# Gate stage of a graph-network kernel: the sigmoid written to SBUF and multiplied there, its fold issued in one run, GpSimd's adds in halves

## The chip, the cores and the metric

The kernel runs on one core of a Trainium2 chip. The metric is the device time of one execution in microseconds. TensorE (PE in the profile) does the matrix products, VectorE (DVE), ScalarE (ACT) and GpSimd (POOL) the elementwise work, and SyncE (SP) issues the DMAs. Semaphores order the engines; each engine works through its own queue in order.

## The reference

The program is a stack of eight layers over 256 graph nodes of 768 features, in float32. Only the first, an RGCN with a query gate, is touched. Its gate runs twice (here with B = 8 graphs, N = 32 nodes each, L = 64 queries, F = 768):

```python
def _gate(h, q, Wg, bg, Wq, bq):
    h3 = h.reshape(B, N, F)
    hg = jnp.einsum('bnf,gf->bng', h3, Wg[:, :F])
    qg = jnp.einsum('blf,gf->blg', q, Wg[:, F:]) + bg
    attn = jax.nn.sigmoid(hg[:, :, None, :] + qg[:, None, :, :])
    qi = jnp.einsum('bnlf,blf->bnf', attn, q)
    alpha = jax.nn.sigmoid(jnp.einsum('bnf,gf->bng', h3, Wq[:, :F]) + jnp.einsum('bnf,gf->bng', qi, Wq[:, F:]) + bq)
    return (alpha * jnp.tanh(qi) + (1.0 - alpha) * h3).reshape(B * N, F)
```

The costly part is `attn` and `qi`: 8 x 32 x 64 x 768 sigmoids (12.6 million), each multiplied by a query element and summed over the 64 queries.

## The kernel before

One gate treats the 768 features in 24 chunks of 32 (CH = 24). The 128 partitions hold 4 groups of 32 features (LA = 4 quarters of the queries), and a chunk has 8 graphs x 16 queries x 32 nodes = 4096 columns, in 4 groups of 1024 columns (GROUP = 4; one group is two graphs). There are two gates, so 48 chunks and 192 groups. Four chunks share one feature block of 128 (index k or K).

The order of work for one group g of chunk c, with u = g % 4:

- **TensorE, `sums(g)`** (line 649): two products that add node row and query row for each pair, into one of three pairs of PSUM banks (`pair_banks`). From the fourth group on it first waits for `gate_prod` of group g - 3, since VectorE reads that pair of banks last.
- **ScalarE** (line 1268): the sigmoid, PSUM to the same place in PSUM, with a bias per partition. Between groups it also writes node rows for the next feature block (`node_rows`, line 1243, 8 in four chunks), copies partial sums out (line 1255, one in two chunks) and takes finished blocks (line 1259, one in four chunks).
- **VectorE** (line 1542): multiplies by the query element, PSUM and `q_re` (SBUF) to `prod(c)` (SBUF). `prod` has two buffers, by the parity of c. VectorE waits for `gate_fold` of chunk c - 2 before it writes the first group of chunk c.
- **GpSimd** (line 432): once all four products of a chunk are there, it adds rows 12 to 15 of the 16 query rows to rows 0 to 3, over all 8 graphs at once (128 x 1024). Ahead of each add it writes query rows for the next feature block (`query_rows`, line 416, 6, 5, 5 and 0 instructions in four chunks; 192 in all), reading `q_nat` and `mask` from SBUF.
- **TensorE, `fold(c, piece)`** (line 662): three pieces of four products each (rows 4 to 7, rows 8 to 11, rows 0 to 3) that sum over partitions and queries in PSUM bank 2. The pieces are placed between the sums: piece 0 of chunk c - 1 after group 2, piece 1 after group 3, piece 2 after group 0 of the next chunk. Only piece 2 waits for GpSimd's add. `join` (line 675) adds the partial sums, once in two chunks.

Behind the last chunk TensorE goes on with the last fold, then with the products of the gate's weights (line 514). The order is written out by hand; nothing plans it. DMAs of the weights run on SyncE's queue into a ring of four slots and are not bound to the gate, apart from its three weight units.

The later attention layers matter only for two lines: line 439 (GpSimd, `att(gi)` times `cN`, both SBUF) and line 1594 (VectorE, `stt(sf, sf, 0.2, sf, ...)`, both inputs in SBUF).

Of the kernel before, what the change touches and what calls it, by code (L numbers as in the profile page):

```python
# [25 lines left out]
ALU = mybir.AluOpType  # L26
ACT = mybir.ActivationFunctionType
# [6 lines left out]
N = 256  # L34
NH = N // P
# [6 lines left out]
B, NB, L = 8, 32, 64  # L42
# [16 lines left out]
LA = 4  # L59
LQ = L // LA  # L60
CH = D // NB
GROUP = B // 2
# [64 lines left out]
def build(nc, weights, small, edges, xin, qT, rows8, row1, out):  # L127
    ctx = ExitStack()
    with ctx:
        sems = {}  # L130

        def sem(name):
            if name not in sems:
                sems[name] = ctx.enter_context(nc.semaphore(name))
            return sems[name]
# [175 lines left out]
        def prod(c):  # L311
            return view(scratch, (c % 2) * B * LQ * NB, B, LQ, NB)


        def pair_banks(g):
            return (0, 4, 6)[g % 3]

        def pair(u):

            return u // 2, u % 2  # L320
# [51 lines left out]
        def _(g):  # L372
# [50 lines left out]
            for gate in range(2):  # L423
                for c in range(CH):
                    K = KD * gate + c // 4
                    if CH * gate + c:
                        g.wait_ge(sem("gate_add"), CH * gate + c)
                    if K + 1 < 2 * KD:
                        query_rows(K + 1, (range(0, 6), range(6, 11), range(11, 16), range(0))[c % 4])
                        g.wait_ge(sem("gate_rows"), 16 * (K + 1) + (6, 11, 16, 16)[c % 4])  # L430
                    g.wait_ge(sem("gate_prod"), CH * GROUP * gate + (c + 1) * GROUP)
                    g.tensor_tensor(prod(c)[:, :, 0:4, :], prod(c)[:, :, 0:4, :], prod(c)[:, :, 12:16, :], ALU.add  # L432
                                    ).then_inc(sem("gate_add"), 1)


            def gat(n):
# [62 lines left out]
        def _(pe):  # L499
# [122 lines left out]
            def gate(r, u0):  # L622
                pe.wait_ge(sem("hT_ready"), r + 1)
                arrived(u0)
                w = unit(u0)
                for j in range(2):
                    for h in range(NH):
                        for k in range(KD):
                            last = mm(ps[:, (6, 2)[j] + h, 0:HD], hT[:, k, h * P:(h + 1) * P],  # L629
                                      w[:, k * D + j * HD:k * D + (j + 1) * HD], start=k == 0, stop=k == KD - 1)  # L630
                    if j == 0:
                        last.then_inc(sem("hg_done"), 1)
                used(u0, last)
                if r == 0:
                    pe.wait_ge(sem("stack_set"), 6 + 8)


                def sums(g):
                    c, u = g // GROUP, g % GROUP
                    k, f = c // 4, slice((c % 4) * P, (c % 4 + 1) * P)  # L640
                    h, e = pair(u)
                    if g % (4 * GROUP) == 0:
                        pe.wait_ge(sem("gate_rows"), 16 * (KD * r + k + 1))
                        pe.wait_ge(sem("gate_nodes"), 8 * (KD * r + k + 1))
                    if g >= 3:
                        pe.wait_ge(sem("gate_prod"), CH * GROUP * r + g - 2)
                    for t in range(2):
                        rows = slice(t * 64, (t + 1) * 64)
                        last = mm(ps[:, pair_banks(g) + t, :], g_in[rows, k % 2, h, e, f],  # L649
                                  sel[rows, e, :, :], start=True, stop=True)  # L650
                    last.then_inc(sem("gate_sum"), 1)

                def fold(c, piece):
                    if piece == 0:
                        pe.wait_ge(sem("gate_prod"), CH * GROUP * r + (c + 1) * GROUP)
                        pe.wait_ge(sem("hg_ready"), 2 * r + 2)
                        if c % 2 == 0 and 12 * r + c // 2:
                            pe.wait_ge(sem("part_ready"), 12 * r + c // 2)
                    if piece == 2:
                        pe.wait_ge(sem("gate_add"), CH * r + c + 1)  # L660
                    for t in range(LA):
                        last = mm(ps[t * NB:(t + 1) * NB, 2, (c % 2) * N:(c % 2 + 1) * N], stack[:, :],  # L662
                                  prod(c)[:, :, (4, 8, 0)[piece] + t, :], start=piece == 0, stop=piece == 2,
                                  skip_group_check=True)
                    if piece == 2:
                        last.then_inc(sem("gate_fold"), 1)


                def join(m):
                    pe.wait_ge(sem("part_ready"), 12 * r + m + 1)  # L670
                    if m % 2 == 0 and KD * r + m // 2:
                        pe.wait_ge(sem("qi_ready"), KD * r + m // 2)
                    for i in range(2):
                        j = (2 * m + i) % 4
                        last = mm(ps[j * NB:(j + 1) * NB, 3, (m // 2 % 2) * N:(m // 2 % 2 + 1) * N], stack[:, :],
                                  part[:, m % 2, i * N:(i + 1) * N], start=True, stop=True, skip_group_check=True)
                    last.then_inc(sem("gate_join"), 1)

                for g in range(CH * GROUP):
                    c, u = g // GROUP, g % GROUP  # L680
                    sums(g)
                    if u == 0 and c >= 2:
                        fold(c - 2, 2)
                    if u == 2 and c >= 1:
                        fold(c - 1, 0)
                    if u == 3 and c >= 1:
                        fold(c - 1, 1)
                    if u == 3 and c >= 3 and c % 2:
                        join((c - 3) // 2)
                fold(CH - 2, 2)  # L690
                for piece in range(3):
                    fold(CH - 1, piece)
                product_T(u0 + 1, 4, hT, True, False)
                join(CH // 2 - 1)
                pe.wait_ge(sem("qi_ready"), KD * (r + 1))
                product_T(u0 + 2, 4, qiT, False, True)


                if r:
                    pe.wait_ge(sem("alpha_ready"), 2 * (r + 1))  # L700
                for k in range(KD):
                    if k % 3 == 0:
                        pe.wait_ge(sem("hn_ready"), 2 * r + k // 3 + 1)
                    for h in range(NH):
                        last = nc.tensor.transpose(ps[:, 4 * r + 2 * h + k // 3, (k % 3) * P:(k % 3 + 1) * P],
                                                   hT[:, k, h * P:(h + 1) * P], ident[:, :])
                last.then_inc(sem("hn_nat"), 1)
# [483 lines left out]
        def _(act):  # L1191
# [36 lines left out]
            for r in range(2):  # L1228
# [34 lines left out]
                for c in range(CH):  # L1263
                    for u in range(GROUP):
                        g = c * GROUP + u
                        act.wait_ge(sem("gate_sum"), CH * GROUP * r + g + 1)
                        b = pair_banks(g)
                        A(ps[:, b:b + 2, :], ps[:, b:b + 2, :], ACT.Sigmoid, bias=bgr[:, c % 4, c // 4:c // 4 + 1]  # L1268
                          ).then_inc(sem("gate_sig"), 1)
                        if u and c % 4 < 3 and c // 4 + 1 < KD:  # L1270
                            node_rows(c // 4 + 1, range(8)[3 * (c % 4) + u - 1:3 * (c % 4) + u])
                        if u == 0 and c >= 3 and c % 2:
                            take_part((c - 3) // 2)
                        if u == 0 and c >= 6 and c % 4 == 2:
                            take_qi((c - 6) // 4)
# [164 lines left out]
        def _(v):  # L1440
# [84 lines left out]
            for r in range(2):  # L1525
# [5 lines left out]
                if r == 0:  # L1531
                    v.wait_ge(sem("late_in"), 32 + 256 + 256)
                for c in range(CH):
                    if c >= 2:
                        v.wait_ge(sem("gate_fold"), CH * r + c - 1)
                    for u in range(GROUP):
                        g = c * GROUP + u
                        h, e = pair(u)
                        bs = slice(4 * h + e, 4 * h + e + 3, 2)
                        b = pair_banks(g)  # L1540
                        v.wait_ge(sem("gate_sig"), CH * GROUP * r + g + 1)
                        tt(prod(c)[:, bs, :, :], ps[:, b:b + 2, :].rearrange("p a (i n) -> p a i n", n=NB),  # L1542
                           q_re[:, c % 4, c // 4, :].rearrange("p (b i) -> p b i", b=B)[:, bs, :].unsqueeze(3).to_broadcast([P, 2, LQ, NB]), ALU.mult
                           ).then_inc(sem("gate_prod"), 1)

# [366 lines left out]
```

## Time and profile before

| | |
|---|---|
| median of 3 runs | 2755.37 us (2751.09 to 2764.58) |
| profiled execution, its own time | 2768.17 us |
| its span, first to last instruction | 2766.6 us |
| mean granted TensorE clock | 0.885 |
| busy: PE, DVE, ACT, POOL | 2185.2, 523.2, 533.6, 280.2 us |
| gate 1, first sigmoid to the end of the last add | 166.5 to 319.4 us |
| gate 2, first sigmoid to last add | about 458.8 to 611.7 us |

In the strip of 40 slices a slice is 69 us; the two gates are slices 3 to 5 and 7 to 9. A row of grouped instructions reads: line, engine, operation, output and inputs by name, count, then busy time and mean duration, then the idle time in front of it and who ended it. A row of the timeline has start and length in us; where several instructions are merged, "x5" counts them and the length is that of all.

### The profile page before, as it was taken

The page shows a single profiled execution, that of the slowest core. Times are in us where ns is not written, and L with a number is a line of the kernel's source. Part 1 is how long each engine was busy: PE and PEld are TensorE (multiplying, and loading weights), DVE is VectorE, ACT ScalarE, POOL GpSimd, SP SyncE. Part 2 cuts the span into 40 slices and gives each one's busy share as a digit, 9 for nine tenths or more (in the row PEclk, how much of TensorE's full clock was granted, in tenths as well). Part 3 has the DMA queues.
Part 4 walks back from the last instruction along what each step waited for, and adds up shares of the span by engine and source line. Part 5 has one row for each costly group of instructions (what it writes and reads, how often), then busy time and mean ns, then how long its engine had stood idle before and what let it go on. Part 6 is the DMA issues. An engine that isn't in the chain of part 4 may idle for free.

```text
span 2766.6 us, 34023 instructions
## 1 busy us (share of the span) xinstructions
PE 2185.2 (79%) x14542; PEld 1282.9 (46%) x14544; DVE 523.2 (19%) x875; ACT 533.6 (19%) x935; POOL 280.2 (10%) x334
## 2 busy tenths in 40 slices
PE   9999999997686665666955655666679999999967
PEld 5832475235562222223622222222466777777743
DVE  6047402762640000000000000000520000000021
ACT  1078514961310000000000000000211111111100
POOL 2137502740100000000000000000100000000000
PEclk9999999998787778778988787778869999999979
DMA  6510022002019999999899899999303777777713
GB/s 184 153 69 1 35 97 108 1 1 103 1 69 402 414 415 417 417 427 419 332 410 422 366 415 422 418 428 425 144 35 144 293 284 288 288 283 293 287 60 148
DMA packets 80305, 686.07 MB, mean 248 GB/s; under 512 B 42953, under 2 KB 42953, under 8 KB 43346
## 3 DMA queue, kind: packets, MB, share of 16 engines
q1 hardware_dynamic: 80210, 684.67, 61.7%
q8 instruction: 77, 1.26, 0.2%
q14 instruction: 18, 0.15, 0.0%
HBM read 683.86 MB, written 0.79 MB: 247 GB/s over the span
## 4 chain that ended last, share of the span: by engine, by line
PE 53%; DMA 26%; ACT 8%; DVE 6%; issue 5%; SPq 1%; POOL 0%; DVEq 0%; POOLq 0%; ACTq 0%
DMA ring<-in_weights 26%; PE ps L1068 9%; PE ps L1046 9%; PE ps L514 7%; PE ps L884 5%; ACT ps L1268 4%; PE ps L895 4%; PE ps L649 3%; PE ps L825 2%; ACT gate_in L1243 2%; PE ps L526 1%; PE ps L629 1%; PE ps L558 1%; PE ps L662 1%; PE ps L835 1%
## 5 line engine op out<-in xcount | busy, mean ns | idle before, releaser
L884 PE MATMUL ps<-ring,scratch 128*32 128x256 f32 x4608 | 376.1, 476 | 284.3 <-DMA ring<-in_weights 282.0
L884 PEld LDWEIGHTS ps<-ring,scratch 128*32 128x32 f32 x4608 | 161.4, 133 | 496.5 <-DMA ring<-in_weights 354.1
L1068 PEld LDWEIGHTS ps<-scratch,ring 128*128 128x128 f32 x2304 | 286.2, 192 | 50.0 <-issue 1.6
L1068 PE MATMUL ps<-scratch,ring 128*128 (+1 forms) x2304 | 287.0, 275 | 0.8 <-issue 0.8
L1046 PE MATMUL ps<-ring,scratch 128*128 128x384 f32 x768 | 278.3, 487 | 0.0
L1542 DVE TENSOR_TENSOR scratch<-ps,qTs 128x1024 f32<-128x1024 f32 x192 | 232.0, 1223 | 204.4 <-ACT ps L1268 202.4
L649 PE MATMUL ps<-sel,gate_in 64*128 64x512 f32 x768 | 211.1, 636 | 10.6 <-DVE scratch L1542 8.2
L895 PE MATMUL ps<-ring,scratch 128*32 128x384 f32 x1536 | 188.9, 622 | 35.2 <-ACT scratch L1352 35.2
L1665 DVE TENSOR_TENSOR scratch<-scratch,ps 128x128 f32<-128x128 f32 x96 | 27.7, 288 | 978.7 <-ACT scratch L1350 978.7
L1268 ACT ACTIVATE ps<-ps,bgr 128x1024 f32<-128x1024 f32 x192 | 205.2, 1083 | 29.7 <-PE ps L649 28.1
L1350 ACT ACTIVATE scratch<-ps 128x128 f32<-128x128 f32 x96 | 26.6, 277 | 822.5 <-PE ps L884 822.5
L1046 PEld LDWEIGHTS ps<-ring,scratch 128*128 128x128 f32 x768 | 132.0, 191 | 52.8
L1403 ACT ACTIVATE scratch<-ps,sm 128x128 f32<-128x128 f32 x192 | 70.5, 367 | 435.2 <-PE ps L1068 435.2
L432 POOL TENSOR_TENSOR scratch<-scratch 128x1024 f32<-128x1024 f32 x48 | 113.0, 2354 | 313.5 <-DVE scratch L1542 306.4
L416 POOL TENSOR_TENSOR gate_in<-gate_in,mask 32x256 f32<-32x256 f32 x192 | 113.4, 606 | 61.0 <-ACT gate_in L1217 52.9
L459 POOL COPY scratch<-scratch 128x192 f32 (+1 forms) x16 | 5.5, 347 | 1035.7 <-DVE scratch L1672 978.7
L649 PEld LDWEIGHTS ps<-sel,gate_in 64*128 64x128 f32 x768 | 59.6, 185 | 107.0 <-DVE scratch L1542 65.3
L1768 DVE COPY scratch<-ps 128x384 f32<-128x384 f32 x8 | 4.5, 558 | 515.2 <-PE ps L1046 515.2
L895 PEld LDWEIGHTS ps<-ring,scratch 128*32 128x32 f32 x1536 | 46.3, 127 | 111.6 <-ACT scratch L1352 57.1
L662 PE MATMUL ps<-scratch,stack 128*32 128x256 f32 x1152 | 92.5, 392 | 5.6 <-POOL scratch L432 2.9
L514 PE MATMUL ps<-scratch,ring 128*128 128x256 f32 x432 | 93.8, 380 | 1.4 <-ACT scratch L1231 1.4
L889 PE MATMUL ps<-ident,scratch 128*128 128x128 f32 x96 | 36.7, 383 | 68.9 <-DVE scratch L1665 68.9
(257 smaller groups left out, 1939.0 us busy)
## 6 DMA issues: line engine op xcount, KB each, us to landing
ring<-in_weights SPq DMA_DIRECT2D x288, 2304.0 KB, 10.6
qTs<-in_qT SPq DMA_DIRECT2D x32, 96.0 KB, 3.0
x<-in_x SPq DMA_DIRECT2D x1, 768.0 KB, 4.3
out<-x SPq DMA_DIRECT2D x1, 768.0 KB, 3.3
sm<-in_small SPq DMA_DIRECT2D x1, 347.0 KB, 4.9
bgr<-in_small SPq DMA_DIRECT2D x16, 0.8 KB
scratch<-in_edges SPq DMA_DIRECT2D x1, 51.0 KB, 1.8
b2r<-in_rows SPq DMA_DIRECT2D x1, 24.0 KB
```

Source lines behind the costliest of these rows:

```text
L416: g.tensor_tensor(g_rows(k, h, 1 - q % 2, pr)[:, 2 * ap:2 * ap + 2, :, :], q_nat[pr, 2 * h + ap, fs].rearrange("p (j n) -> p j n", n=NB) . ...
L432: g.tensor_tensor(prod(c)[:, :, 0:4, :], prod(c)[:, :, 0:4, :], prod(c)[:, :, 12:16, :], ALU.add).then_inc(sem("gate_add"), 1)
L514: last = mm(feat(bank)[:, n, :], w[:, k * D + n * P:k * D + (n + 1) * P], act[:, k, :], start=start and k == 0 and n % 2 == 0, stop=stop a ...
L649: last = mm(ps[:, pair_banks(g) + t, :], g_in[rows, k % 2, h, e, f], sel[rows, e, :, :], start=True, stop=True)
L662: last = mm(ps[t * NB:(t + 1) * NB, 2, (c % 2) * N:(c % 2 + 1) * N], stack[:, :], prod(c)[:, :, (4, 8, 0)[piece] + t, :], start=piece == 0 ...
L884: last = mm(ps[32 * j:32 * j + 32, 0, 0:2 * P], xe[par][:, 3 * part + kk, :], ring[:, u % RING, b:b + 2 * P], start=part == 0 and kk == 0, ...
L895: last = mm(ps[32 * j:32 * j + 32, 2 + c, 0:HD], e_hT[:, 32 * j:32 * j + 32], ring[:, u % RING, b:b + HD], start=gi == 0, stop=gi == GROUP ...
L1046: last = mm(ps[:, 2 + c, 0:HD], mid2[F % 2], unit2(U)[:, b:b + HD], start=F == 0, stop=F == FT2 - 1)
L1068: last = mm(ps[:, F % 2, 0:CAP2], unit2(U)[:, b:b + P], xsel2[:, k, bass.ds(i * CAP2, CAP2)], start=k == 0, stop=k == KD - 1)
L1268: A(ps[:, b:b + 2, :], ps[:, b:b + 2, :], ACT.Sigmoid, bias=bgr[:, c % 4, c // 4:c // 4 + 1]).then_inc(sem("gate_sig"), 1)
L1403: A(mid2[F % 2], ps[:, F % 2, 0:CAP2], ACT.Relu, bias=S("fb1")[:, bass.ds(i * FT2 + F, 1)]).then_inc(sem("mid2" + t), 1)
L1542: tt(prod(c)[:, bs, :, :], ps[:, b:b + 2, :].rearrange("p a (i n) -> p a i n", n=NB), q_re[:, c % 4, c // 4, :].rearrange("p (b i) -> p b ...
```

## The change

The sigmoid now writes to `prod(c)` in SBUF, and VectorE multiplies there in place: its first input is `prod(c)` in SBUF instead of a PSUM bank. The sums therefore wait for `gate_sig` (the sigmoid) of group g - 3 in place of `gate_prod`. The wait for `gate_fold` of chunk c - 2 moves from VectorE to ScalarE. The fold of a chunk is issued in one run of twelve products after the sums of group 3 of the next chunk, with the join in front of it in every second chunk. GpSimd's add is cut into two halves of four graphs (128 x 512 each); the first waits for two products, the second for all four.

```diff
--- before.py
+++ after.py
@@ gpsimd
-                        g.wait_ge(sem("gate_add"), CH * gate + c)
+                        g.wait_ge(sem("gate_add"), 2 * (CH * gate + c))
...
-                    g.wait_ge(sem("gate_prod"), CH * GROUP * gate + (c + 1) * GROUP)
-                    g.tensor_tensor(prod(c)[:, :, 0:4, :], prod(c)[:, :, 0:4, :], prod(c)[:, :, 12:16, :], ALU.add
-                                    ).then_inc(sem("gate_add"), 1)
+                    for h in range(NH):
+                        bs = slice(4 * h, 4 * h + 4)
+                        g.wait_ge(sem("gate_prod"), CH * GROUP * gate + c * GROUP + 2 * h + 2)
+                        if h:
+                            g.wait_ge(sem("gate_add"), 2 * (CH * gate + c) + 1)
+                        g.tensor_tensor(prod(c)[:, bs, 0:4, :], prod(c)[:, bs, 0:4, :], prod(c)[:, bs, 12:16, :],
+                                        ALU.add).then_inc(sem("gate_add"), 1)
@@ tensor
-                        pe.wait_ge(sem("gate_prod"), CH * GROUP * r + g - 2)
+                        pe.wait_ge(sem("gate_sig"), CH * GROUP * r + g - 2)
...
-                def fold(c, piece):
...
+                def fold(c):
+                    pe.wait_ge(sem("gate_prod"), CH * GROUP * r + (c + 1) * GROUP)
+                    pe.wait_ge(sem("hg_ready"), 2 * r + 2)
+                    if c % 2 == 0 and 12 * r + c // 2:
+                        pe.wait_ge(sem("part_ready"), 12 * r + c // 2)
+                    for i in range(4, 12):
+                        t = i % LA
+                        mm(ps[t * NB:(t + 1) * NB, 2, (c % 2) * N:(c % 2 + 1) * N], stack[:, :],
+                           prod(c)[:, :, i, :], start=i < 8, stop=False, skip_group_check=True)
+                    pe.wait_ge(sem("gate_add"), 2 * (CH * r + c + 1))
+                    for i in (0, 1, 2, 3):
+                        last = mm(ps[i * NB:(i + 1) * NB, 2, (c % 2) * N:(c % 2 + 1) * N], stack[:, :],
+                                  prod(c)[:, :, i, :], start=False, stop=True, skip_group_check=True)
+                    last.then_inc(sem("gate_fold"), 1)
...
                 for g in range(CH * GROUP):
                     c, u = g // GROUP, g % GROUP
                     sums(g)
-                    if u == 0 and c >= 2:
-                        fold(c - 2, 2)
-                    if u == 2 and c >= 1:
-                        fold(c - 1, 0)
-                    if u == 3 and c >= 1:
-                        fold(c - 1, 1)
                     if u == 3 and c >= 3 and c % 2:
                         join((c - 3) // 2)
-                fold(CH - 2, 2)
-                for piece in range(3):
-                    fold(CH - 1, piece)
+                    if u == 3 and c >= 1:
+                        fold(c - 1)
+                fold(CH - 1)
@@ scalar
+                        h, e = pair(u)
+                        bs = slice(4 * h + e, 4 * h + e + 3, 2)
                         b = pair_banks(g)
-                        A(ps[:, b:b + 2, :], ps[:, b:b + 2, :], ACT.Sigmoid, bias=bgr[:, c % 4, c // 4:c // 4 + 1]
-                          ).then_inc(sem("gate_sig"), 1)
+                        if u == 0 and c >= 2:
+                            act.wait_ge(sem("gate_fold"), CH * r + c - 1)
+                        A(prod(c)[:, bs, :, :], ps[:, b:b + 2, :].rearrange("p a (i n) -> p a i n", n=NB),
+                          ACT.Sigmoid, bias=bgr[:, c % 4, c // 4:c // 4 + 1]).then_inc(sem("gate_sig"), 1)
@@ vector
-                    if c >= 2:
-                        v.wait_ge(sem("gate_fold"), CH * r + c - 1)
...
-                        tt(prod(c)[:, bs, :, :], ps[:, b:b + 2, :].rearrange("p a (i n) -> p a i n", n=NB),
+                        tt(prod(c)[:, bs, :, :], prod(c)[:, bs, :, :],
```

## Rows read from the trace of the kernel before

**Rows 1.** The page: busy time of each engine over the whole span.
```profile
PE 2185.2 (79%) x14542; PEld 1282.9 (46%) x14544; DVE 523.2 (19%) x875; ACT 533.6 (19%) x935; POOL 280.2 (10%) x334
```

**Rows 2.** Stretches: length; busy PE, PEld, DVE, ACT, POOL; clock; DMA.
```profile
210.00:260.00 50.00, 48.45 (x328) 14.13 (x324) 38.22 (x32) 45.19 (x54) 36.69 (x39) 1.00 0.00 1
...
850.00:900.00 50.00, 34.75 (x311) 13.77 (x311) 2.40 (x6) 2.90 (x11) 0.82 (x3) 0.72 1.00 418
```

**Rows 3.** The chain that ended last, through gate 1: start, length, what.
```profile
235.47 1.24 DVE scratch L1542
...
261.03 1.24 DVE scratch L1542
...
293.25 1.92 PE ps L649 x8
298.99 1.92 PE ps L649 x8
305.17 1.92 PE ps L649 x8
```

**Rows 4.** Groups of instructions by line, both gates (164 to 640 us).
```profile
L1542 DVE TENSOR_TENSOR scratch<-ps,qTs 128x1024 f32<-128x1024 f32 x192 | 232.0, 1223 | 204.4 <-ACT ps L1268 202.4
L1268 ACT ACTIVATE ps<-ps,bgr 128x1024 f32<-128x1024 f32 x192 | 205.2, 1083 | 29.7 <-PE ps L649 28.1
L432 POOL TENSOR_TENSOR scratch<-scratch 128x1024 f32<-128x1024 f32 x48 | 113.0, 2354 | 313.5 <-DVE scratch L1542 306.4 <-PE ps L649 7.0
L1251 ACT ACTIVATE xT<-ps 128x768 f32<-128x768 f32 x2 | 1.6, 810 | 3.4 <-PE ps L629 3.4
```

**Rows 5.** The timeline in gate 1, around 250 us, then 295 us.
```profile
250.97 0.63 ACT L1243 ACTIVATE gate_in<-xT 32x512 f32<-32x512 f32 x1
...
251.41 3.11 POOL L416 TENSOR_TENSOR gate_in<-gate_in,mask 32x256 f32<-32x256 f32 x5
...
295.10 0.64 PE L662 MATMUL ps<-scratch,stack 128*32 128x256 f32 x8
...
295.66 1.13 PE L649 MATMUL ps<-sel,gate_in 64*128 64x512 f32 x4
...
296.72 0.64 PE L662 MATMUL ps<-scratch,stack 128*32 128x256 f32 x8
```

**Rows 6.** ScalarE from PSUM to SBUF: ns min/median/max of two lines.
```profile
L1282 ACT ACTIVATE xT<-ps,sm x12: 465/478/500, 352.7 to 648.4; 128x256 f32<-128x256 f32 x12
L1255 ACT ACTIVATE xn<-ps x24: 587/597/597, 185.3 to 612.9; 128x512 f32<-128x512 f32 x24
```

**Rows 7.** A product of two SBUF inputs on VectorE, GpSimd idle.
```profile
L1547 DVE TENSOR_TENSOR scratch<-scratch,hT x2: 1757/1758/1758, 338.3 to 632.2; 128x1536 f32<-128x1536 f32 x2
```

**Rows 8.** The timeline of VectorE, then GpSimd, in the first attention layer.
```profile
705.01 1.76 DVE L1594 SCALAR_TENSOR_TENSOR scratch<-scratch 128x1536 f32<-128x1536 f32 x1
...
712.33 3.92 DVE L1594 SCALAR_TENSOR_TENSOR scratch<-scratch 128x1536 f32<-128x1536 f32 x1
...
729.10 4.54 DVE L1594 SCALAR_TENSOR_TENSOR scratch<-scratch 128x1536 f32<-128x1536 f32 x1
...
711.21 3.43 POOL L439 TENSOR_TENSOR scratch<-scratch,cN 128x1536 f32<-128x1536 f32 x1 [99.54 <-ACT scratch L1310]
...
728.59 3.43 POOL L439 TENSOR_TENSOR scratch<-scratch,cN 128x1536 f32<-128x1536 f32 x1 [5.76 <-ACT scratch L1310]
```

**Rows 9.** The timeline of VectorE, then GpSimd, at the program's start.
```profile
5.62 0.41 DVE L1485 TENSOR_SCALAR scratch<-scratch 128x768 bf16<-128x768 f16 x1
...
8.96 0.77 DVE L1485 TENSOR_SCALAR scratch<-scratch 128x768 bf16<-128x768 f16 x1
...
11.10 0.41 DVE L1485 TENSOR_SCALAR scratch<-scratch 128x768 bf16<-128x768 f16 x1
...
5.64 0.85 POOL L400 COPY sel<-stack 32x512 f32<-32x512 f32 x1
...
8.91 0.61 POOL L402 COPY sel<-ramp 32x512 f32<-32x512 f32 x1
```

More of the change, by code:

```diff
@@ L651, in sums @@
                     last.then_inc(sem("gate_sum"), 1)
-                def fold(c, piece):
[L654 to L666, printed above, removed]
+                def fold(c):
[12 more added lines that the diff above has]
+                    last.then_inc(sem("gate_fold"), 1)
                 def join(m):
@@ L1539, in _ @@
                         bs = slice(4 * h + e, 4 * h + e + 3, 2)
-                        b = pair_banks(g)
                         v.wait_ge(sem("gate_sig"), CH * GROUP * r + g + 1)
-                        tt(prod(c)[:, bs, :, :], ps[:, b:b + 2, :].rearrange("p a (i n) -> p a i n", n=NB),
+                        tt(prod(c)[:, bs, :, :], prod(c)[:, bs, :, :],
                            q_re[:, c % 4, c // 4, :].rearrange("p (b i) -> p b i", b=B)[:, bs, :].unsqueeze(3).to_broadcast([P, 2, LQ, NB]), ALU.mult
```

## The prediction

> **What bounds the kernel now.** I read the page first: TensorE is busy for 79% of the span, the other engines for a tenth to a fifth [rows 1]. That says nothing about the gates, so the table of stretches came next. Inside a gate all four engines work: in 50 us TensorE 48.5, ScalarE 45.2, VectorE 38.2, GpSimd 36.7, with the clock at 1.00 and hardly a DMA [rows 2]. No engine idles much and none is quite full, so the chain that ended last is needed. It comes back to line 1542 every 25.56 us (235.47 to 261.03), that is four chunks: 6.39 us a chunk. In the last feature block, where ScalarE has no node rows to write, line 649 recurs after 5.74 and 6.18 us, mean 5.96 [rows 3].
>
> The chunk of 6.39 us is a ring of three. TensorE may not refill a pair of banks before VectorE has multiplied out of it; ScalarE's node rows (0.63 us, in front of the next sigmoid [rows 5]) push the sigmoid back, the sigmoid pushes the product back, the product pushes the sums back. VectorE waited 202 us in total for line 1268, with 1.22 us a product [rows 4]; its own work is 4 x 1.22 = 4.9 us of 6.39. GpSimd's is 2.35 for the add [rows 4] and, over four chunks, 16 query rows at 3.11 / 5 = 0.62 us [rows 5], so 2.5 a chunk: 4.85 together. Both have about 1.5 us to spare in a chunk. In the last block TensorE alone sets the pace: a sums takes 1.06 us up to the fold (295.66 to 296.72) and a piece of the fold 0.56 up to the next sums (295.10 to 295.66) [rows 5], 4 x 1.06 + 3 x 0.56 = 5.9.
>
> **What the change takes away.** (1) The sums wait for the sigmoid in place of the product, so VectorE leaves the ring; with three pairs of banks, 1.06 + 1.12 us over three groups binds nothing. (2) The fold in one run: two sums in a row take 1.92 us instead of 2 x 1.06 [rows 3], so 0.86 for each that follows another. TensorE's chunk is then 1.06 + 3 x 0.86 + at most 3 x 0.56 for the fold + 0.22 for half a join (6.18 - 5.74 = 0.44 for one) = 5.5 us, from 5.96. (3) The last add of each gate, in front of the products of line 514, is a half: 1.28 instead of 2.35 us, 2 x 1.07 = 2 us saved. The half's price: 128x1536 takes 3.43 [rows 8] and 128x1024 2.35 [rows 4], 2.10 ns a column and 0.20 us of lead, so 512 columns take 1.28.
>
> **What it adds.** (4) The sigmoid into SBUF. No row has it at 1024 columns. Line 1282, a sigmoid with a bias from PSUM to SBUF, takes 0.478 at 256; copies give the slope, 0.597 at 512 and 0.810 at 768 [rows 4, 6], 0.83 ns a column. So 0.478 + 768 x 0.00083 = 1.12 us against 1.08 [rows 4]. I take +0.03; the bounds are 0 (nothing but the destination differs) and +0.07 (twice that). In a chunk ScalarE has 4 x 1.12 + 2 x 0.63 + 0.60 / 2 = 6.04 us: without anything else, this would be the pace. (5) A second add and its wait: 2 x 1.28 = 2.56 against 2.35 on GpSimd, whose chunk is now 5.05 us; behind it wait the next query rows and the fold. (6) The wait for the fold now stands in ScalarE's queue, with the sigmoids, node rows and copies behind it; for them wait VectorE and, through the banks, TensorE. TensorE itself stands in the fold until the second half is added. From the last product it is 1.28 + a piece of fold 0.56 + join 0.44 + sums 1.06 = 3.3 us to the next sigmoid; ScalarE has three filled pairs, 3 x 1.12 = 3.4 us, to cover it. It is just covered; if the add is late, it is not. The weights' DMAs are passed by nothing.
>
> (7) The product in place. Alone it costs nothing: two SBUF inputs take 1.757 us at 1536 columns [rows 7], and 1.757 less 512 columns at 1.04 ns (one column at the 1.22 and 1.757 of rows 4 and 7) is the 1.22 of now. But it is not alone: GpSimd is at work for 36.7 of 50 us [rows 2]. The attention layer shows this meeting. Line 1594, also with two SBUF inputs, takes 1.76 us when GpSimd is idle, and 3.92 and 4.54 when GpSimd's line 439 runs [rows 8]. Line 439 ends at 711.21 + 3.43 = 714.64 and the VectorE instruction at 712.33 + 3.92 = 716.25, 1.61 later; in the other pair 732.02 and 733.64, 1.62 later. So VectorE did nothing until GpSimd was through, and then needed 1.61 for 1536 columns. All six such meetings in the trace end 1.61 to 1.62 us apart, and GpSimd's times (3.42 to 3.44) are unmoved, since it was first each time. That GpSimd waits too, when it is second, is less well shown: a copy at 5.64, begun just behind a VectorE instruction at 5.62, took 0.85 against 0.61. There also, where both have a queue, VectorE gets one turn after each copy (8.96 + 0.77 = 9.73, the copy's end 9.52) and takes 0.77 for 0.41 [rows 9]. Today's product, with one input in PSUM, holds 1.22 us beside a busy GpSimd [rows 4]: it is the second SBUF input that brings this in.
>
> The Trainium skill (SBUF — State Buffer, section "Who interferes with whom") says the same of a VectorE instruction with two SBUF inputs and a GpSimd instruction that reads SBUF: the first holds the shared pair for its whole length, the other blocks. The trace agrees (1.61 us behind GpSimd's end). By this rule each GpSimd instruction counts whole, which is the dear end of the sum below.
>
> **The sum.** VectorE and GpSimd take turns. In a chunk VectorE needs 4 x 1.61 x 1024 / 1536 = 4 x 1.07 = 4.3 us, GpSimd 5.05 us in six instructions.
> - Dear end: 4.3 + 5.05 = 9.33 us.
> - Cheap end: the 0.20 us of lead of each of the six lies under a product: 9.33 - 1.2 = 8.13 us.
> - I take the middle, 8.73: four products can cover four leads, not six.
>
> Per stretch: 40 chunks with node and query rows, 40 x (8.73 - 6.39) = +93.6. Gate 1's last block still writes query rows for gate 2: 4 x (8.73 - 5.96) = +11.1. Gate 2's last block writes none: 4.3 + 2.56 less 0.2 is 6.65, 4 x 0.69 = +2.8. Ends, -2.1. Sum +105 us; with 8.13 it is +78, with 9.33 +132. Edits 1, 2 and 4 lie under this pace and count 0; without that cover edits 1 and 2 would be worth the gain of the third rival.
>
> The clock: TensorE would be busy for 5.5 of 8.73 us, 63%. At 70% busy, in the expert layer, the granted clock was 0.72 [rows 2]. At that clock TensorE needs 5.5 / 0.72 = 7.6 us, still under 8.73, so I take 0. The other end: fold, join and sums in the way to the next sigmoid (2.06 us) take twice as long, once in two chunks, 1.0 us a chunk, +48 us.
>
> The profiled execution took 2768.2 us (span 2766.6), 12.8 over the median of 2755.4. 2768.2 + 105 = 2873; against the median, 2755.4 + 105 = 2860.
>
> **The rivals.**
> - *TensorE's clock decides.* If the mean clock falls under 5.5 / 8.73 = 0.63, the sums and folds set the pace; at 10 us a chunk it is 44 x 3.6 + 3 = +160, 2915. For it: 0.72 at 70% busy. Against: a TensorE that sets the pace is busy, and at 97% busy it had 1.00 [rows 2].
> - *Only VectorE gives way.* GpSimd was never second to a two-input product in this trace. Then a product waits for what is left of one GpSimd instruction, of 5.05 / 6 = 0.84 us on average: between half (4 x 1.49 = 6.0 us, under today's 6.39) and all of it (4 x 1.91 = 7.6, +57 us): 2755 to 2812.
> - *Faster: the turns cost nothing here.* One mechanism: a product whose second input repeats each element 32 times might need the shared path too seldom to be blocked. Then ScalarE sets the pace, 6.04 us: 40 x (6.39 - 6.04) + 8 x (5.96 - 5.5) + 2 = 20 us less, 2735. It decides as soon as VectorE and GpSimd together fit in ScalarE's 6.04 us; their bounds are 8.13 to 9.33. For it: no row shows such an operand against GpSimd. Against: six meetings of six.
>
> **How the numbers follow.** Turns as summed 0.71 (2833 to 2888, with the clock up to 2936); the clock's rival 0.08; only VectorE gives way 0.12; faster 0.09. No change means within 0.5%, about 14 us, what a measurement of this kernel can tell. A good third of the third case's 0.12 falls there: same 0.05, slower 0.71 + 0.08 + 0.07 = 0.86, faster 0.09. The range runs from 2785, the middle of the one-sided case, to 2940: 0.71 + 0.06 + 0.04 = 0.81. The forecast is 2860.
>
> **What would show it.** In the profile after: line 1542's mean above 1.22, near 1.6 to 2.0 us, with GpSimd named nowhere as its releaser; GpSimd's rows over 0.62 and half adds over 1.28 (if at 0.61 and 1.28 throughout, the one-sided case); four chunks every 35 us or so instead of 25.56; TensorE's busy share down to 60 to 75% with the clock under 1.00; the sigmoid at 1.10 to 1.15 us. A product of 1.22 throughout would refute the forecast. A last add of 1.28 in front of line 514 shows edit 3.

## The result, and the profile after

The changed kernel takes 2878.8 us (median of 4 runs, 2871.4 to 2880.3) against 2760.0 for the kernel before beside it: ratio 1.0413, 95% interval 1.0375 to 1.0451, slower. The forecast was 2860 in 2785 to 2940. The profiled execution took 2871.4 us (span 2869.8), against 2768.2 (2766.6) before, +103. The medians lie 119 apart, because the profiled execution before was 8 us above its median and the one after 7 us below.

The page after: busy time and granted clock, then groups by line, with count, busy time and mean ns, and the idle time in front with its releaser.

```profile
PE 2193.5 (76%) x14544; PEld 1306.4 (46%) x14544; DVE 606.0 (21%) x875; ACT 532.2 (19%) x935; POOL 436.7 (15%) x382
...
PEclk9998889889878787788897778777768999999979
...
L1541 DVE TENSOR_TENSOR scratch<-scratch,qTs 128x1024 f32<-128x1024 f32 x192 | 313.5, 1688 | 230.9 <-ACT scratch L1270 229.6
...
L1270 ACT ACTIVATE scratch<-ps,bgr 128x1024 f32<-128x1024 f32 x192 | 208.3, 1113 | 135.4 <-PE ps L653 133.6
...
L436 POOL TENSOR_TENSOR scratch<-scratch 128x512 f32<-128x512 f32 x96 | 178.3, 1857 | 266.5 <-DVE scratch L1541 258.5
...
L416 POOL TENSOR_TENSOR gate_in<-gate_in,mask 32x256 f32<-32x256 f32 x192 | 204.6, 1081 | 61.0 <-ACT gate_in L1215 52.9
...
L668 PE MATMUL ps<-scratch,stack 128*32 128x256 f32 x384 | 40.0, 479 | 109.3 <-POOL scratch L436 109.1
```

The query row in the page before:

```profile
L416 POOL TENSOR_TENSOR gate_in<-gate_in,mask 32x256 f32<-32x256 f32 x192 | 113.4, 606 | 61.0 <-ACT gate_in L1217 52.9
```

Lines have moved: 1541 is the product (1542 before), 1270 the sigmoid (1268), 436 the half add (432), 653 the sums (649), 668 the last four products of a fold. VectorE's product has gone from 1.22 [rows 4] to 1.69 us, GpSimd's query row from 0.61 to 1.08. A half add takes 1.86 us, 1.26 at its shortest, where a whole one took 2.35 [rows 4]. GpSimd is busy 157 us longer, nearly all of it longer instructions. No row names GpSimd as the product's releaser: this wait stands inside the duration of the product, not in front of it, and so shows only in the durations. The new wait that has a row is line 668, 109 us for the half add.

The source view of two lines (ns min/median/max):

```profile
L1541 DVE TENSOR_TENSOR scratch<-scratch,qTs x192: 1209/1629/2302, 166.1 to 717.5; 128x1024 f32<-128x1024 f32 x192
```
```profile
L416 POOL TENSOR_TENSOR gate_in<-gate_in,mask x192: 602/1470/1594, 63.7 to 684.3; 32x256 f32<-32x256 f32 x192
```

The shortest of each is its time in the kernel before; the medians are 0.4 and 0.87 us above. The chain that ended last, by line, through gate 1 and the products of the gate's weights behind it, before and then after, and some of its pieces after:

```profile
by line: ACT ps L1268 35.1%; PE ps L649 21.6%; ACT gate_in L1243 14.5%; PE ps L662 8.7%; PE ps L514 6.0%; DVE scratch L1542 4.4%; PE ps L629 2.5%; PE ps L675 1.5%; issue 1.5%; ACT xn L1255 1.4%; POOL scratch L432 1.4%; ACT qiT L1259 0.9%; A
...
by line: POOL gate_in L416 37.5%; POOL scratch L436 30.6%; PE ps L518 8.6%; issue 6.1%; DVE scratch L1541 4.1%; ACT scratch L1270 4.0%; PE ps L653 3.0%; PE ps L668 2.2%; PE ps L633 1.1%; PE ps L664 0.7%; ACT L1270 0.5%; ACT gate_in L1241 0.
...
258.83 2.03 PE ps L653 x4
...
280.53 2.13 POOL scratch L436
...
330.20 2.03 PE ps L653 x4
```

It ran mostly through the sigmoid and the sums before (57% of 160 to 330 us); now it runs through GpSimd's two lines (68% of 160 to 400 us). It repeats every eight chunks, 330.20 - 258.83 = 71.4 us, 8.92 us a chunk against 6.39. The stretch of those eight chunks (PE, PEld, DVE, ACT, POOL busy; clock), answering to [rows 2]:

```profile
258.80:330.20 71.40, 50.03 (x342) 19.37 (x338) 51.61 (x32) 46.02 (x54) 66.06 (x49) 0.86 0.00 1
```

GpSimd is busy for 93% of it. The timeline of GpSimd shows it with and without VectorE at work beside it:

```profile
271.22 9.23 POOL L416 TENSOR_TENSOR gate_in<-gate_in,mask 32x256 f32<-32x256 f32 x6
280.53 3.53 POOL L436 TENSOR_TENSOR scratch<-scratch 128x512 f32<-128x512 f32 x2
284.14 3.11 POOL L416 TENSOR_TENSOR gate_in<-gate_in,mask 32x256 f32<-32x256 f32 x5
```

Beside VectorE's products (eleven in 17.96 us from 263.57 on, 1.63 each) six rows take 9.23 us, 1.54 each. That fits 1.07 for a product and 0.47 for the row. From 284.14 to 287.25 VectorE has nothing to do, and five rows take 3.11 us, 0.62 each, as before. VectorE had nothing because TensorE stood 7.2 us in front of line 668 and ScalarE 7.8 us for its next sums.

By gate, from the first sigmoid to the end of the last add: gate 1 from 152.9 to 212.2 us, gate 2 from 152.8 to 203.3: +59.3 and +50.5, together 110. The stretches outside the gates took 7 us less in this pair of executions. That is within what single executions differ by (2751 to 2782 us before), and the change does not touch them. How the 119 us between the medians divide between gates and the rest is not shown; the 110 are read from one execution of each kernel.

### The profile page after: what moved, and what is told of

Its sections match the earlier page's. It is cut to its first block, busy times and chain, and to the rows that moved or that the text cites. A ratio compares the mean times of both kernels' runs of the same rounds, so it can differ in the third digit from the quotient of the medians.

```text
span 2869.8 us, 34111 instructions
## 1 busy us (share of the span) xinstructions
PE 2193.5 (76%) x14544; PEld 1306.4 (46%) x14544; DVE 606.0 (21%) x875; ACT 532.2 (19%) x935; POOL 436.7 (15%) x382
## 3 DMA queue, kind: packets, MB, share of 16 engines
q1 hardware_dynamic: 80210, 684.67, 59.3%
## 4 chain that ended last, share of the span: by engine, by line
PE 49%; DMA 25%; POOL 10%; DVE 7%; issue 5%; ACT 3%; SPq 1%; DVEq 0%; POOLq 0%; ACTq 0%
DMA ring<-in_weights 25%; PE ps L1066 9%; PE ps L1044 9%; PE ps L518 7%; POOL gate_in L416 6%; POOL scratch L436 5%; PE ps L882 4%; PE ps L893 4%; PE ps L823 2%; DVE scratch L1541 2%; PE ps L530 1%; PE ps L633 1%; PE ps L562 1%; DVE scratch L1593 1%; PE ps L833 1%
## 5 line engine op out<-in xcount | busy, mean ns | idle before, releaser
L1541 DVE TENSOR_TENSOR scratch<-scratch,qTs 128x1024 f32<-128x1024 f32 x192 | 313.5, 1688 | 230.9 <-ACT scratch L1270 229.6
L1270 ACT ACTIVATE scratch<-ps,bgr 128x1024 f32<-128x1024 f32 x192 | 208.3, 1113 | 135.4 <-PE ps L653 133.6
L436 POOL TENSOR_TENSOR scratch<-scratch 128x512 f32<-128x512 f32 x96 | 178.3, 1857 | 266.5 <-DVE scratch L1541 258.5
L416 POOL TENSOR_TENSOR gate_in<-gate_in,mask 32x256 f32<-32x256 f32 x192 | 204.6, 1081 | 61.0 <-ACT gate_in L1215 52.9
L653 PEld LDWEIGHTS ps<-sel,gate_in 64*128 64x128 f32 x768 | 78.7, 215 | 125.9 <-issue 82.5
L668 PE MATMUL ps<-scratch,stack 128*32 128x256 f32 x384 | 40.0, 479 | 109.3 <-POOL scratch L436 109.1
```

Source lines behind the costliest of these rows:

```text
L416: g.tensor_tensor(g_rows(k, h, 1 - q % 2, pr)[:, 2 * ap:2 * ap + 2, :, :], q_nat[pr, 2 * h + ap, fs].rearrange("p (j n) -> p j n", n=NB) . ...
L436: g.tensor_tensor(prod(c)[:, bs, 0:4, :], prod(c)[:, bs, 0:4, :], prod(c)[:, bs, 12:16, :], ALU.add).then_inc(sem("gate_add"), 1)
L1270: A(prod(c)[:, bs, :, :], ps[:, b:b + 2, :].rearrange("p a (i n) -> p a i n", n=NB), ACT.Sigmoid, bias=bgr[:, c % 4, c // 4:c // 4 + 1]).t ...
L1541: tt(prod(c)[:, bs, :, :], prod(c)[:, bs, :, :], q_re[:, c % 4, c // 4, :].rearrange("p (b i) -> p b i", b=B)[:, bs, :].unsqueeze(3).to_br ...
```

## The experiments

The theory is that the product, with two SBUF inputs, and GpSimd's instructions that read SBUF run by turns. The rivals: the new order (a run of twelve folds behind the add), the banks, the clock.

**The product in place, alone.** After, with fold and adds as before.

```diff
@@ against after
-                def fold(c):
+                def fold(c, piece):
...
-                        g.wait_ge(sem("gate_prod"), CH * GROUP * gate + c * GROUP + 2 * h + 2)
+                    g.wait_ge(sem("gate_prod"), CH * GROUP * gate + (c + 1) * GROUP)
```

> Only the product in place: sigmoid to SBUF, multiplied there, the sums waiting for the sigmoid and ScalarE waiting for the fold; but the fold again in three pieces between the sums and GpSimd's add whole. Turns theory (a VectorE instruction with two SBUF inputs and a GpSimd instruction that reads SBUF run one after the other): the time stays near that of the changed kernel, 2850 to 2890, 2% at most away from it, with the product's mean near 1.6 to 1.7 us and the query row near 1.1 us. Rival, the order (the run of twelve folds stands behind the add and holds up the sums): most of the 120 us are gone, 2750 to 2790, whatever the product takes. Rival, only GpSimd's two adds with their leads: 2840.

Measured: 2860.9 us, ratio 1.0349 (1.0313 to 1.0385). The product takes 1.79 us and the query row 1.25, both somewhat above what was expected. Most of the loss comes with this part of the change, 3.5% of 4.1%, without the new order of folds and adds. The moved waits are still in it; the runs with reads taken away and with the query elements in PSUM keep these too.

**Fold in one run and half adds, alone.** The other half of the diff, on the kernel before.

```diff
@@ against before
-                def fold(c, piece):
+                def fold(c):
...
+                        g.tensor_tensor(prod(c)[:, bs, 0:4, :], prod(c)[:, bs, 0:4, :], prod(c)[:, bs, 12:16, :],
```

> Only the fold in one run and the adds in halves; sigmoid in PSUM and the product out of PSUM, as before. Turns theory: the product keeps its 1.22 us, the query row 0.61, the half add 1.28; the time is that of the kernel before within 1% (2740 to 2790), either way, since the ring of three remains and ScalarE's queue has less cover at the fold. Order rival: 2840 to 2880, as the changed kernel, since the order is the same.

Measured: 2760.3 us, ratio 0.9992 (0.9964 to 1.0020); product 1.22, half add 1.27, row 0.61. The chain repeats every 25.65 us (four chunks), as before. This part changes nothing measurable by itself.

**Without GpSimd's adds.** After, with sixteen rows folded on TensorE.

```diff
@@ against after
-                    for i in range(4, 12):
+                    for i in range(4, 16):
...
-                        g.tensor_tensor(prod(c)[:, bs, 0:4, :], prod(c)[:, bs, 0:4, :], prod(c)[:, bs, 12:16, :],
-                                        ALU.add).then_inc(sem("gate_add"), 1)
```

> The changed kernel without GpSimd's adds: TensorE folds all sixteen query rows, sixteen products in the run instead of twelve. GpSimd has the query rows alone. Turns theory: GpSimd and VectorE need 4 x 1.07 + 4 x 0.47 (the row without its lead) = 6.2 to 6.8 us a chunk, TensorE 6.1, ScalarE 6.04: 6.2 to 6.8 against 6.39, so 2745 to 2775, product mean 1.3 to 1.5 us. If the adds were all of it, faster than before (2735). If the clock or TensorE's fold were the cause, 2850 and more, since TensorE gets work on top.

Measured: 2753.8 us, ratio 0.9979 (0.9948 to 1.0010): with more work on TensorE, the loss is gone. From the page of this kernel:

```profile
L1531 DVE TENSOR_TENSOR scratch<-scratch,qTs 128x1024 f32<-128x1024 f32 x192 | 281.2, 1529 | 146.4 <-ACT scratch L1260 145.7
```

and its chain through gate 1, a single piece of one line:

```profile
207.68 107.17 DVE scratch L1531 x69
```

Here VectorE sets the pace: 69 products in a row, 107.17 / 69 = 1.553 us each. GpSimd works through 70 query rows in the same stretch, sixteen of them in 24.62 us, 1.54 each, so one row goes with each product. That makes 4 x 1.55 = 6.2 us a chunk, at the low end of what was expected. A turn is 0.33 us longer than a product alone: that is what a row costs VectorE. With their undisturbed times added, 1.22 + 0.62 = 1.84 us, a turn would be longer than the 1.55 measured; so neither holds the other up for its full length.

**GpSimd only writes.** After, with GpSimd's adds and most query rows made into memsets of an idle stretch. It leaves those adds and query rows out.

```diff
@@ against after
-                        g.tensor_tensor(prod(c)[:, bs, 0:4, :], prod(c)[:, bs, 0:4, :], prod(c)[:, bs, 12:16, :],
...
+                        for i, w in enumerate((512, 512, 128)):
...
+                            g.memset(dead[:, 0:w], 0.0).then_inc(sem("gate_add"), 1)
...
+                    if K >= 2 and K != 7:
...
+                        g.memset(dead[pr, 0:512], 0.0).then_inc(sem("gate_rows"), 1)
```

> The changed kernel, but GpSimd's instructions in the gates only write: the adds are three memsets each (128 x 512, 512, 128 columns, 1.24 us together, as a half add alone) and the query rows from the third feature block on (but for the eighth) a memset of 32 x 512 (0.52 us for 0.61), to a part of xn that is idle. It leaves out the adds and those query rows, so later layers may take other branches and only the gates are to be read. Turns theory, by reads: the product falls to 1.22 us where only memsets run, and four chunks take 24 to 25.5 us instead of 35.7. If any SBUF access of GpSimd blocks (writes too): product near 1.6 us, four chunks over 32 us. If it is the order of the waits, the chunks stay near 8.9 us with a product of 1.22.

Measured: 2751.1 us for the whole, ratio 0.9956 (0.9928 to 0.9983), the gates' chain repeating every 23.8 us (215.55 to 239.35), 5.95 us a chunk, just under the 24 expected for four. Groups by line, 200 to 640 us:

```profile
L1546 DVE TENSOR_TENSOR scratch<-scratch,qTs 128x1024 f32<-128x1024 f32 x172 | 207.5, 1233 | 114.6 <-ACT scratch L1275 112.0
...
L442 POOL MEMSET xn<- 128x512 f32 (+1 forms) x259 | 108.4, 419 | 192.8 <-DVE scratch L1546 179.7
```

The same product, in place, with a GpSimd at work just beside it, takes 1.23 us. The memsets write but read nothing, so what the product waits for are GpSimd instructions that read. The Trainium skill (SBUF — State Buffer, section "Who interferes with whom") states this limit: a two-input VectorE instruction meets a GpSimd instruction that reads SBUF, not one that only writes it. The run agrees, 1.23 us beside writes and 1.69 beside reads.

**Two pairs of banks** (a control), and then **the query elements in PSUM**, so that the product has one SBUF input.

```diff
@@ against after, both
-            return (0, 4, 6)[g % 3]
+            return (0, 4)[g % 2]
...
@@ the second only
...
+                        link(copy(ps[:, bank, :].rearrange("p (j b i) -> p j b i", j=4, b=B),
+                                  q_re[:, :, c // 4, :].rearrange("p j (b i) -> p j b i", b=B)))
...
-                           q_re[:, c % 4, c // 4, :].rearrange("p (b i) -> p b i", b=B)[:, bs, :].unsqueeze(3).to_broadcast([P, 2, LQ, NB]), ALU.mult
+                           ps[:, bank, (c % 4) * P:(c % 4 + 1) * P].rearrange("p (b i) -> p b i", b=B)[:, bs, :].unsqueeze(3).to_broadcast([P, 2, LQ, NB]), ALU.mult
```

> The changed kernel with two pairs of PSUM banks for the sums instead of three (banks 6 and 7 lie idle), the control for the next run. GpSimd sets the pace of the changed kernel, so one pair less should cost little: 2865 to 2910, product mean 1.6 to 1.7 us. If the banks mattered, 2920 and more.

> As the run before, but the query elements of a feature block are first copied by VectorE into PSUM bank 6 or 7 (128 x 512, once in four chunks, about 0.7 us), and the product takes its second input from there: one SBUF input, one PSUM input, everything else as in the changed kernel. Turns theory: product 1.22 us, query row 0.61, half add 1.28, the 120 us are gone: 2735 to 2790, four chunks 24 to 26.5 us (the two pairs of banks may hold up ScalarE at the fold). Order rival, or if it is the in-place write that blocks and not the second input: four chunks over 32 us, 2850 and more.

Measured: 2862.8 us with two pairs (1.0375, 1.0322 to 1.0428; product 1.71 us), no slower than the changed kernel, so the banks do not matter there; 2758.5 with the query elements in PSUM (1.0000, 0.9972 to 1.0028). With two pairs of banks in both, one operand's place is worth 104 us. Groups by line of the second:

```profile
L1546 DVE TENSOR_TENSOR scratch<-scratch,ps 128x1024 f32<-128x1024 f32 x192 | 231.1, 1220 | 84.0 <-ACT scratch L1270 81.8
...
L436 POOL TENSOR_TENSOR scratch<-scratch 128x512 f32<-128x512 f32 x96 | 122.2, 1273 | 304.3 <-DVE scratch L1546 299.3 <-PE ps L653 2.5
L416 POOL TENSOR_TENSOR gate_in<-gate_in,mask 32x256 f32<-32x256 f32 x170 | 100.5, 606 | 7.3
```

Still in place, still written to SBUF by ScalarE, and all three durations are back to 1.22, 1.27 and 0.61. It is the second SBUF input, not the write in place and not the wait for the fold in ScalarE's queue. The gates' chain now repeats every 25.7 us (216.11 to 241.85), where the kernel before had 25.56: the loss is undone, and nothing is gained.

**The same with the fold in three pieces.**

```diff
@@ against the run before
-                def fold(c):
+                def fold(c, piece):
```

> The same product with its second input in PSUM and two pairs of banks, but the fold in three pieces and whole adds as in the kernel before. Turns theory: again 1.22 us a product; ScalarE or TensorE sets the pace (5.96 to 6.4 us a chunk): 2735 to 2770. Against the run before it shows what the run of twelve folds is worth when GpSimd is out of the way: I expect the pieces to be a few us better with two pairs of banks, since a run of twelve has cover of two groups only.

Measured: 2765.0 us (1.0028, 0.9999 to 1.0057). The product holds 1.22 us. I had expected the pieces to be the better order with two pairs; they are 6.5 us worse in the median, and the intervals overlap.

**A busier TensorE.**

```diff
@@ against after
-                    for i in range(4, 12):
+                    for i in 3 * tuple(range(4, 12)):
```

> The changed kernel, but TensorE issues the eight fold products ahead of the wait for the adds three times over (the first of each round starts its sum anew, so the result stands): 16 products more a chunk, 0.85 us of TensorE at full clock, mostly inside its wait for GpSimd. Clock rival: with TensorE busier the granted clock in the gates rises from 0.81 to 0.86 to near 1.00 and the time falls by 20 us or more. Turns theory: GpSimd sets the pace whatever the clock; at most 10 us faster, from the sums and folds (2.03 and 1.08 us where the clock was half) that stand in the way of ScalarE once in eight chunks, and about as much may be lost where the extra products are not covered: 2865 to 2890.

Measured: 2884.4 us (1.0452, 1.0396 to 1.0509). The granted clock did rise, from 0.83 to 1.00 in the stretch from 530 to 580 us and from 0.81 to 0.94 in 210 to 260, and the time did not fall. The clock does not set the pace; a gain of a few us could be hidden by the sixteen extra products.

**Half, and three quarters, of the groups in place**, without GpSimd's adds.

```diff
@@ against the run without adds
+        def in_place(g):
+            return g % 2 == 1
...
+                        A(prod(c)[:, bs, :, :] if in_place(g) else banks, banks,
```

(`g % GROUP > 0` in the second.)

> The kernel without GpSimd's adds (sixteen rows folded on TensorE), but only every second group's sigmoid goes to SBUF and is multiplied there; the others stay in PSUM, with the sums three groups on waiting for the product. Turns theory: a product out of PSUM takes 1.22 us, one in place up to 1.54 beside the query rows, so VectorE has 2 x 1.22 + 2 x 1.54 = 5.5 us a chunk and leaves the pace to ScalarE and TensorE, about 6.0 to 6.1: four chunks 24 to 24.6 us instead of 25.6, 10 to 15 us off the kernel before, 2735 to 2752 where before has 2760. If the place of the product were not what sets its length, both kinds would show the same mean.

> The same with three of four groups in place (all but a chunk's first). Turns theory: VectorE has 1.22 + 3 x 1.54 = 5.85 us a chunk, just under the others' 6.0: within 5 us of the run with half in place, 2738 to 2758. Together with the run without adds (all four in place, 6.2 us a chunk) it gives the price by dose: 0 to 0.32 us a product, only as long as query rows are queued.

Measured: 2772.2 us (1.0052, 1.0028 to 1.0077) and 2781.3 (1.0103, 1.0062 to 1.0143): both 0.5 to 1% slower than before, not faster. The times missed. The two kinds of product of one kernel (half in place) have the same line and count, and their means differ the way that was expected, but by 0.05 us:

```profile
L1536 DVE TENSOR_TENSOR scratch<-scratch,qTs 128x1024 f32<-128x1024 f32 x96 | 122.5, 1276 | 23.7 <-ACT scratch L1264 23.4
L1536 DVE TENSOR_TENSOR scratch<-ps,qTs 128x1024 f32<-128x1024 f32 x96 | 117.3, 1222 | 194.5 <-ACT ps L1264 194.2
```

The longest product in place takes 1.58 us, the longest out of PSUM 1.23; the median is 1.23 for both. Only some products in place met a query row: from 268.52 us on GpSimd wrote sixteen rows in 12.83 us, after 14 us without work. What I had left out: a group that stays in PSUM keeps VectorE in the ring of the banks, and ScalarE may have no cover for sixteen products in one run, which was not tested by itself. Its chain has the fold (1.43 us, 24 instructions) every 13.4 us for two chunks, 6.7 us a chunk, with TensorE waiting 0.7 us for the product ahead of the last sums.

**Query rows with one tensor input**, without adds.

```diff
@@ against the run without adds
-                    g.tensor_tensor(g_rows(k, h, 1 - q % 2, pr)[:, 2 * ap:2 * ap + 2, :, :],
...
+                    for i in range(2):
+                        last = g.tensor_scalar(g_rows(k, h, 1 - q % 2, pr)[:, 2 * ap + i, :, :],
+                                               q_nat[pr, 2 * h + ap, fs].rearrange("p (j n) -> p j n", n=NB),
+                                               mask[pr, i:i + 1], None, ALU.mult)
```

> The kernel without GpSimd's adds and all products in place, with each query row written by two GpSimd instructions of one SBUF tensor input (the mask as a scalar per partition, 32 x 128 columns each) instead of one with two tensor inputs and 256 columns. In the run without adds VectorE sets the pace: a product waits for one query row each time, 1.07 + 0.47 = 1.54 us. Turns theory: what counts is how long one GpSimd instruction reads; a row of 128 columns at one input should read for about 0.11 us (from copies of 32 x 512 in 0.62 and memsets, 0.83 ns a column), so a product beside it takes 1.22 to 1.30 us, VectorE needs 4.9 to 5.2 us a chunk and ScalarE and TensorE set the pace, 5.95 to 6.05: four chunks 24 us, 12 to 20 us under the kernel before. If the number of GpSimd's instructions counts and not their length, products stay at 1.5 us or more (two turns for each product): no gain, 2750 to 2775.

Measured: 2850.3 us (1.0328, 1.0294 to 1.0361), 90 us worse, a clear miss. Groups by line:

```profile
L417 POOL TENSOR_SCALAR gate_in<-gate_in,mask 32x128 f32<-32x128 f32 x384 | 362.6, 947 | 290.3 <-PE ps L644 210.6 <-ACT gate_in L1205 52.9 <-POOL gate_in L417 2.0
L1531 DVE TENSOR_TENSOR scratch<-scratch,qTs 128x1024 f32<-128x1024 f32 x192 | 234.0, 1242 | 283.5 <-ACT scratch L1260 281.5
```

The product is nearly undisturbed, as expected. But the GpSimd instruction alone takes 0.60 us, not the 0.30 or so that 0.11 us of reading and 0.20 of lead give, so there is twice the work, and beside products it takes up to 2.64: this time GpSimd is the one that waits. Its rows came late, TensorE waited 81 us for them, and the loss went through the query rows (61% of the chain that ended last) instead of the product. Why this form loses where the two-input form took its turn stays open.

## Why the prediction was right, point by point

- *The step that decides (7)*, a product with two SBUF inputs beside GpSimd's reads: right, in sign and kind. In place alone costs +3.5%; putting one input into PSUM takes all of it away; letting GpSimd only write takes it away too.
- *GpSimd waits too when it is second*, which the prediction took from one copy in the trace before [rows 9]: right. Rows 0.61 to 1.54, half adds 1.27 to 1.76 and 2.1. The one-sided rival is out.
- *The sum.* Chunks with rows were put at 8.73 us and took 8.92; the last block of gate 2 at 6.65, and its adds start at 703.24, 709.93 and 716.62, 6.7 apart. By gate the sum was 46.8 + 11.1 - 1.1 = +57 and 46.8 + 2.8 - 1.1 = +49, measured +59 and +51. The middle between the bounds was chosen for a reason that does not hold in detail. A product costs GpSimd less than the 1.07 us of the sum: 32 rows and 16 half adds alone are 32 x 0.62 + 16 x 1.28 = 40.3 us of the 66.1, so 32 products cost it 25.7 us, 0.80 each. By turns alone a chunk would take 66.1 / 8 = 8.26 us, close to the cheap end of 8.13. Against that come 5.3 us in eight chunks when GpSimd itself waits, because TensorE, ScalarE and then VectorE had run dry behind a late add. I had counted no such gap, 0.67 us a chunk. That the two together come out at 8.92, next to the 8.73 of the middle, is luck. The dear end, 9.33, in which each instruction counts whole by the rule that the prediction cites, is not reached: here the measurement decides.
- *The time*: 2878.8 for 2860. Of the 19 us, 5 are the gates' sum (110 for 105) and 5 the starting point (2760.0 for 2755.4); no run shows where the other 9 lie.
- *The cover of the fold (6)*, "just covered; if the add is late, it is not": it was not. Line 668 waited 109 us. The sum gave this no term of its own; it is where the gap above comes from.
- *The sigmoid (4)*: 1.113 us for the 1.12 given; hidden.
- *Edits 1 and 2 hidden*: right. Without GpSimd's reads the same order runs at 5.95 us a chunk, near the 6.04 of the third rival; on their own, with the product still in the ring, the fold and the adds gave 0.
- *Edit 3*: the last half add of gate 2 took 1.27 us as given. In gate 1 the last four halves stood together (7.09 us) with the fold of chunk 22 waiting among them, so the 1 us there was not seen.
- *The clock*: 0.81 to 0.86 with TensorE busy for 70%, where 63% had been worked out; raising it won nothing, as taken. Its rival is out.

## What to carry to other kernels

Before moving a VectorE operand from PSUM to SBUF, ask whether the instruction then has two SBUF inputs and what GpSimd reads at that time; here GpSimd was busy for 73% of the stage, and holding one of the two inputs in PSUM was worth 104 us, beside a loss of 119. Two engines that seem to have 1.5 us to spare in a chunk each have none together, if they must take turns: add their times, here a little less than their sum. The row to look for is one that the kernel already has, here a two-input instruction that ended 1.61 us behind GpSimd's end six times of six.

## What the runs showed of the hardware that I had not expected

- GpSimd's tensor_scalar on 32 x 128 with a scalar per partition takes 0.60 us, as long as its tensor_tensor on 32 x 256 (0.61), and beside two-input products it is the one that waits (mean 0.95, up to 2.64 us, product 1.24).
- A two-input product of VectorE (1.22 us alone) and a tensor_tensor of GpSimd on 32 x 256 (0.62 alone) alternate one to one when both have a queue, at 1.55 us a turn over 69 turns: less than the sum of the two.
- GpSimd's memsets beside the same product cost it next to nothing (1.23 us).
